# A graph kernel in fixed ticks: three PSUM banks in turn, eight load buffers, and the dense work inside the first edge pass

## The chip, the cores and the metric

The kernel runs on one core of a Trainium2 chip. The metric is the device time of one execution in microseconds (us), lower is better. Engines are TensorE (PE, with its weight loads as PEld), VectorE (DVE), ScalarE (ACT), GpSimd (POOL) and SyncE (SP), which here only issues DMAs.

## The reference, cut to what matters

```python
x = layernorm(x + L0(x, edge_attr_256, src, dst))        # x: 50000 nodes x 256
x = layernorm(x + conv2(relu(conv1(x))))                 # both over 12500 edges
# L0:   m = x[src] @ W[:256] + edge_attr_256 @ W[256:]
#       h = segment_sum(m * rsqrt(deg)[dst], dst) + bias  (destinations are sorted)
# conv: q, k, v, e = projections; alpha = softmax over the edges of one dst of q[dst].(k[src]+e)/8
#       out = segment_sum((v[src]+e) * alpha, dst) + x @ Ws + bs
```

A node that is the destination of no edge needs only the dense part: `layernorm(x1 + relu(x1 @ Ws1 + bs1) @ Ws2 + bs2)` with `x1 = layernorm(x + bias)`. The kernel computes this dense part for all 50000 nodes and overwrites the rows of nodes with edges at the end.

## The kernel before

The edges stand in 100 tiles of 127 (TILES), the nodes in 98 groups of 512 (GROUPS, 4 rows a partition). Each engine has its program written out by hand; semaphores join them. The stages in order:

1. **First edge pass**, 107 steps (EDGE_STEPS). Step `o` gathers the source and destination rows (POOL), transposes an edge tile (`g_transposes(o + 1)`), makes its messages (`messages(o)`, 12 matmuls into bank 6), sums them by destination (`g_sums(o - 1)`, one matmul whose first row carries the sum of the tile before) and normalises (`g_rows` on VectorE).
2. **Rows**: VectorE works out which tile row holds a node's sum (`m_same`, `m_gate`, `r_last`, `dst_at`).
3. **Projections of layer 1** (L1283 to L1295), 100 tiles; **softmax**; **combining pass of layer 1**, 100 tiles; then the same three of layer 2.

In a combining pass, SyncE loads a tile's value rows `c_in` (256 KB) and its broadcast row of destinations `e_row` (64 KB). POOL weighs (`weigh`, L541 and L542 into `e_rhs`), ScalarE copies the carried sum into row 0 (`carry`, L736), TensorE sums with `e_eq` (L1355), VectorE builds a later `e_eq` (L874), divides and adds (`e_z`, L1117), and in layer 2 also takes the moments for the last layernorm, whose square root ScalarE makes (`deviation`, L744) and whose result POOL scatters to `out`. `c_in` and `e_row` have EB = 4 buffers: `load_sv(t + 3)` waits until `c_z` of tile t - 1.

The **dense part** goes along as ticks. Tick `k` handles six groups at different depth: load `k + 2`, add the bias `k + 1` (POOL, L429), moments `k` (L828, L834), normalise `k - 1` (ACT, L614), transpose `k - 2` (L1156), first product `k - 3` (`h_product`, L1166 and L1169, banks 2 and 3), second product `k - 4` (`y_product`, L1183 and L1187, bank 4), normalise `k - 5`, store `k - 6`. A tick is four quarters; `quarters(start, count, i, parts)` deals `count` quarters to `parts` places, so that a step of the first pass gets three or four quarters, beginning anywhere in a tick. Of the 424 quarters 364 stand in the first edge pass, behind the edge work of each step, 8 in the rows stage, 10 in each softmax and 32 in the combining pass of layer 1:

```python
FIRST_QUARTER, LAST_QUARTER = -8, 4 * (GROUPS + 6)
IN_ROWS, IN_SOFTMAX = 8, 10
IN_COMBINE = 32
FOR_EDGES = LAST_QUARTER - 2 * IN_SOFTMAX - IN_COMBINE - IN_ROWS
```

What orders the work is thus each engine's written order and the semaphores; the DMA queues of SyncE and POOL are in order too.

## Time and profile before

| | us |
|---|---|
| median of 3 runs | 2878.2 (2871.01 to 2893.74) |
| profiled execution, its own time | 2865.69 |
| span of its instructions | 2863.9 |
| granted TensorE clock, mean | 0.891 of full speed |
| busy: PE, DVE, ACT, POOL | 2222.9, 1983.4, 1399.0, 1430.5 |

A busy share is an average over stages with different limits, so the stages are read apart. The first edge pass with its share of ticks lies from about 28 to 1201 us, the rows stage to 1230, the projections of layer 1 to 1750, softmax and combining pass to 2096, then layer 2 to the end.

### The profile page before, as it was taken

The numbers are of one execution on the slowest core, as the hardware profiler recorded it, in microseconds if no ns is written. First come the engines' busy times: TensorE is split into PE (matmuls) and PEld (weight loads), VectorE is DVE, ScalarE is ACT, GpSimd is POOL, SyncE is SP. The second block draws the span as 40 slices with busy tenths as digits, with TensorE's granted clock in tenths as the row PEclk, the third lists the DMA queues.
The fourth block names the chain that finished last, engine by engine and source line by source line (L and its number), as shares of the span: only waits on it lengthen the run. The fifth ranks groups of instructions, "written<-read, shape, count | busy, mean of one in ns | idle before, by whom it ended". The sixth has DMA issues, their size and how long they took to land. (4 is left out here: it accounts for less than half of the span.)

```text
span 2863.9 us, 46372 instructions
## 1 busy us (share of the span) xinstructions
PE 2222.9 (78%) x12226; PEld 1767.6 (62%) x12226; DVE 1983.4 (69%) x6669; ACT 1399.0 (49%) x3397; POOL 1430.5 (50%) x1510
## 2 busy tenths in 40 slices
PE   4878878778888888779999997555579999974443
PEld 3766666667666666658888886334357777751111
DVE  7777777777777777767777777665556566567776
ACT  4655655555565555546665664433333333333333
POOL 7555555544555554256666662322244444415665
PEclk9999999999999999989999999776689999975555
DMA  6454444444444444245555553555555555535554
GB/s 187 146 144 139 139 133 136 135 128 142 146 139 152 140 137 140 80 125 170 176 170 168 172 176 120 159 158 163 165 163 166 166 168 164 168 116 153 155 159 123
DMA packets 303029, 428.59 MB, mean 150 GB/s; under 512 B 47428, under 2 KB 204240, under 8 KB 302768
## 3 DMA queue, kind: packets, MB, share of 16 engines
q1 hardware_dynamic: 262768, 335.62, 37.8%
q0 software_dynamic: 40000, 90.00, 11.0%
q8 instruction: 101, 1.65, 0.2%
q14 instruction: 160, 1.31, 0.2%
HBM read 244.82 MB, written 182.53 MB: 149 GB/s over the span
## 5 line engine op out<-in xcount | busy, mean ns | idle before, releaser
L614 ACT ACTIVATE d_x<-d_x,d_rs 128x256 f32<-128x256 f32 x784 | 405.9, 589 | 199.0 <-DVE d_rs L814 199.0
L429 POOL TENSOR_TENSOR d_x<-d_x,b_all 128x1024 f32<-128x1024 f32 x98 | 237.9, 2428 | 485.3 <-DMA d_x<-in_x 485.1
L1295 PE MATMUL bank<-w_qs,e_inT 128*128 128x512 f32 (+1 forms) x1800 | 435.4, 383 | 0.0
L1355 PE MATMUL bank<-e_rhs,e_eq 128*128 128x260 f32 x400 | 211.0, 626 | 288.6 <-ACT e_rhs L736 226.1
L1187 PE MATMUL bank<-w_qs,d_hT 128*128 128x256 f32 x2352 | 376.2, 308 | 0.0
L1169 PE MATMUL bank<-d_x1T,w_qs 128*128 128x512 f32 x1176 | 368.0, 451 | 0.0
L1295 PE MATMUL bank<-w_kv,e_inT 128*128 128x512 f32 x1200 | 347.2, 424 | 0.0
L1187 PEld LDWEIGHTS bank<-w_qs,d_hT 128*128 128x128 f32 x2352 | 330.3, 204 | 10.0 <-issue 3.9
L1355 PEld LDWEIGHTS bank<-e_rhs,e_eq 128*128 128x128 f32 x400 | 91.8, 283 | 394.4 <-issue 356.1
L1295 PEld LDWEIGHTS bank<-w_qs,e_inT 128*128 128x128 f32 x1800 | 308.5, 192 | 40.6
L1210 PE MATMUL bank<-w,e_inT 128*128 128x256 f32 x1200 | 183.0, 307 | 133.7 <-ACT e_rhs L582 133.7
L623 ACT ACTIVATE d_hT<-bank 128x512 fp32r<-128x512 f32 x196 | 116.1, 592 | 345.2 <-PE bank L1169 345.2
L974 DVE TENSOR_TENSOR e_inT<-bank,e_inT 128x512 fp32r<-128x512 f32 x200 | 137.6, 688 | 205.6 <-ACT e_inT L676 205.2
L828 DVE BATCH_NORM_STATS2 d_st<-d_x 128x6 f32<-128x256 f32 x784 | 274.8, 412 | 3.6 <-issue 0.3
L1169 PEld LDWEIGHTS bank<-d_x1T,w_qs 128*128 128x128 f32 x1176 | 240.7, 205 | 57.4 <-issue 6.5
L712 ACT ACTIVATE e_sv<-bank 128x256 f32<-128x256 f32 x200 | 77.0, 385 | 392.8 <-PE bank L1295 392.8
L844 DVE SCALAR_TENSOR_TENSOR d_hT<-bank,d_hT 128x512 fp32r<-128x512 f32 x196 | 133.2, 680 | 184.3 <-ACT d_hT L623 183.9
L1210 PEld LDWEIGHTS bank<-w,e_inT 128*128 128x128 f32 x1200 | 164.0, 208 | 154.2 <-issue 154.2
L1295 PEld LDWEIGHTS bank<-w_kv,e_inT 128*128 128x128 f32 x1200 | 226.2, 189 | 42.7
L736 ACT ACTIVATE e_rhs<-bank 1x260 f32<-1x260 f32 x198 | 74.4, 376 | 314.4 <-POOL e_rhs L542 293.1
L541 POOL COPY e_rhs<-ex 128x4 f32<-128x4 f32 x200 | 37.1, 185 | 370.9 <-DMA c_in<-self_val 275.6
L432 POOL DMA_INDIRECT e_sd<-h_table,src_at x100 | 99.9, 999 | 199.3 <-PE bank L1288 189.1
(171 smaller groups left out, 4966.6 us busy)
## 6 DMA issues: line engine op xcount, KB each, us to landing
self_val<-e_sv SPq DMA_DIRECT2D x200, 256.0 KB, 2.6
c_in<-self_val SPq DMA_DIRECT2D x200, 256.0 KB, 2.8
d_x<-in_x SPq DMA_DIRECT2D x98, 512.0 KB, 5.0
out<-d_x SPq DMA_DIRECT2D x97, 512.0 KB, 3.1
e_row<-in_dst_rows SPq DMA_DIRECT2D x300, 64.0 KB, 3.6
e_attr<-in_attr SPq DMA_DIRECT2D x100, 128.0 KB
z_table<-e_sd SPq DMA_DIRECT2D x100, 128.0 KB, 4.2
z_table<-e_z SPq DMA_DIRECT2D x100, 128.0 KB, 3.6
```

Source lines behind the costliest of these rows:

```text
L429: nc.gpsimd.tensor_tensor(v, v, b0_all[:, None, :].to_broadcast([P, J, D]), ALU.add).then_inc(x_biased, 1)
L432: nc.gpsimd.indirect_dma_start(out=dst, out_offset=None, in_=table, in_offset=bass.IndirectOffsetOnAxis(ap=index, axis=0), bounds_check=ro ...
L614: last = nc.scalar.activation(v, v, ACT.Identity, bias=d_rs[:, 1, which, j:j + 1], scale=d_rs[:, 0, which, j:j + 1])
L623: nc.scalar.activation(d_hT[:, g % 2, HI, m * GROUP:(m + 1) * GROUP], H_BANK[m][:, :], ACT.Relu).then_inc(hT_hi, 1)
L828: last = nc.vector.bn_stats(d_st[:, which, j, :], d_x[:, g % DB, j * D:(j + 1) * D])
L844: nc.vector.scalar_tensor_tensor(d_hT[:, g % 2, LO, c], H_BANK[m][:, :], 0.0, d_hT[:, g % 2, HI, c].bitcast(F32), ALU.max, ALU.subtract).t ...
L974: nc.vector.tensor_tensor(e_inT[:, t % 2, LO, :], IN_BANK[t % 2][:, :], e_inT[:, t % 2, HI, :].bitcast(F32), ALU.subtract)
L1169: last = nc.tensor.matmul(H_BANK[m][:, :], w_qs[0][:, w, kk, o:o + P], d_x1T[:, g % 2, d, kk * GROUP:(kk + 1) * GROUP], start=False, stop= ...
L1187: last = nc.tensor.matmul(dst, d_hT[:, g % 2, d, at:at + P], w_qs[1][:, w, kk, D:2 * D], start=False, stop=(d, w, kk) == (HI, HI, 1))
L1210: last = nc.tensor.matmul(GM_BANK[:, 0:D], cols(e_inT[:, t % 2, d, :], kk), w0[:, w, kk, :], start=(d, w, kk) == (LO, HI, 0), stop=(d, w, ...
L1295: last = nc.tensor.matmul(out_, cols(e_inT[:, t % 2, d, :], first + kk), w[:, p, kk, col:col + width], start=False, stop=(d, p, kk) == (HI ...
L1355: nc.tensor.matmul(TOT_BANK[t % TB][:, 0:CW], e_eq[:, t % EB, :], e_rhs[:, t % EB, :], start=True, stop=True).then_inc(c_tot, 1)
```

## The change

Every tick is now whole and belongs to one step, 104 of the 106 ticks stand in the 107 steps of the first edge pass (2 stay in the rows stage, none in the softmaxes and the combining pass), and the parts of a tick stand in a fixed order around and between the parts of the edge step, a different one on each engine. The dense products no longer own their banks: banks 2 to 4 go round in the order in which the four products of a tick are made. `c_in` and `e_row` get eight buffers (CB) and are loaded up to six and seven tiles ahead; `e_sd` has no memory of its own any more and is laid over the last four buffers of `c_in`, so the fifth load of a combining pass waits for `exp_done`.

```diff
+CB = 8
+FIRST_TICK, LAST_TICK = -2, GROUPS + 6
+IN_ROWS = 8
+IN_SOFTMAX = (0, 0)
+IN_COMBINE = 0
+FOR_EDGES = LAST_TICK - (IN_ROWS + sum(IN_SOFTMAX) + IN_COMBINE) // 4
...
-        e_sd = sb("e_sd", [P, EB, 2, D])
+        c_in = sb("c_in", [P, CB, 2 * D])
+        e_sd = c_in[:, EB:CB, :].rearrange("p b (r d) -> p b r d", r=2)
-        e_row = sb("e_row", [P, EB, P], I32)
+        e_row = sb("e_row", [P, CB, P], I32)
...
-        T_BANK, H_BANK, Y_BANK = (bank[0], bank[1]), (bank[2], bank[3]), bank[4]
+        T_BANK, W_BANK = bank[0:2], bank[2:5]
...
+        def ticks(i):
+
+            n = FOR_EDGES - FIRST_TICK
+            return range(FIRST_TICK + n * i // EDGE_STEPS, FIRST_TICK + n * (i + 1) // EDGE_STEPS)
+
+
+        def h_use(g, m):
+            return W_BANK[(4 * (g + 3) + m) % 3][:, :]
+
+        def y_use(g, m):
+            return W_BANK[(4 * (g + 4) + 2 + m) % 3][:, :]
...
+                    if t == EB:
+                        sp.wait_ge(exp_done, l + 1)
+                    if t >= CB:
+                        sp.wait_ge(weighed, u - CB + 1)
+                        sp.wait_ge(c_z, u - CB + 1)
...
-                for t in range(-3, TILES + 4):
-                    if t + 3 < TILES:
-                        reused(sp, c_eq, l * TILES + t + 3, EB)
-                        load_row(t + 3)
-                    load_sv(t + 3)
+                for t in range(-7, TILES + 4):
+                    if t + 7 < TILES:
+                        reused(sp, c_eq, l * TILES + t + 7, CB)
+                        load_row((l + 1) * TILES + t + 7, t + 7)
+                    load_sv(t + 6)
...
# ScalarE
                 if q == 0:
                     deviations(k)
-                    normalise(0, k - 1, k)
+                    h_high(k - 3, 0)
+                    normalise(0, k - 1, k, range(2))
                 elif q == 1:
-                    h_high(k - 3, 0)
-                elif q == 2:
-                    normalise(1, k - 5, k)
-                else:
                     h_high(k - 3, 1)
                     x1_high(k - 2)
...
+                elif q == 2:
+                    normalise(0, k - 1, k, range(2, J))
+                else:
+                    normalise(1, k - 5, k, range(J))
+
+            for i in range(EDGE_STEPS):
+                o = FIRST_STEP + i
                 rhs(o - 1)
                 degree(o - 2)
+                for k in ticks(i):
+                    dense(k, 0)
+                    dense(k, 1)
                 g_high(o + 1)
...
+                for k in ticks(i):
+                    dense(k, 2)
+                    dense(k, 3)
...
# VectorE
+            for i in range(EDGE_STEPS):
+                o = FIRST_STEP + i
+                for k in ticks(i):
+                    dense(k, 0)
                 g_rows(o - 2)
+                if 0 <= o + 2 < TILES:
+                    dve.wait_ge(row_in[(o + 2) % CB], row_landed(o + 2))
+                    reused(dve, g_tot, o + 2, EB)
+                    equal(o + 2, o + 2).then_inc(g_eq, 1)
+                for k in ticks(i):
+                    dense(k, 1)
+                    dense(k, 2)
                 g_low(o + 1)
...
+                for k in ticks(i):
+                    dense(k, 3)
...
# TensorE, h_product and y_product
-                if g:
-                    pe.wait_ge(hT_lo, 2 * (g - 1) + m + 1)
+
+                if g >= 1 and m == 0:
+                    pe.wait_ge(hT_lo, 2 * g)
+                elif g >= 2:
+                    pe.wait_ge(y_sum, 2 * (g - 2) + 1)
...
-                if g or m:
-                    pe.wait_ge(y_sum, 2 * g + m)
+
+                if g >= 1 and m == 0:
+                    pe.wait_ge(y_sum, 2 * g)
+                elif m == 1 and g + 1 < GROUPS:
+                    pe.wait_ge(hT_lo, 2 * (g + 1) + 1)
...
+            for i in range(EDGE_STEPS):
+                o = FIRST_STEP + i
+                for k in ticks(i):
+                    dense(k, 0)
+                    dense(k, 1)
                 g_transposes(o + 1)
+                for k in ticks(i):
+                    dense(k, 2)
+                    dense(k, 3)
                 messages(o)
                 g_sums(o - 1)
```

On TensorE in the middle of the first edge pass, before (banks 5, 6 and 7 are the edge tile's transposes, messages and sums; `w_qs1` marks the second dense product, `w_qs0` the first):

```order
L1183 MATMUL bank4<-bias_mm,ones_bf 128x256
L1187 MATMUL bank4<-w_qs1,d_hT 128x256 x6
L1166 MATMUL bank2<-ones_bf,bias_mm 128x512
L1169 MATMUL bank2<-d_x1T,w_qs0 128x512 x6
L1200 MATMUL bank5<-ident,e_sd 128x128 x2
L1200 MATMUL bank5<-ident,e_attr 128x128 x2
L1210 MATMUL bank6<-w0,e_inT 128x256 x12
L1220 MATMUL bank7<-e_rhs,e_eq 128x257
```

And after, from the second half of one tick's second product to the next step's transposes:

```order
L1222 MATMUL bank3<-bias_mm,ones_bf 128x256
L1226 MATMUL bank3<-w_qs1,d_hT 128x256 x6
L1249 MATMUL bank6<-w0,e_inT 128x256 x12
L1259 MATMUL bank7<-e_rhs,e_eq 128x257
L1202 MATMUL bank4<-ones_bf,bias_mm 128x512
L1205 MATMUL bank4<-d_x1T,w_qs0 128x512 x6
L1202 MATMUL bank2<-ones_bf,bias_mm 128x512
L1205 MATMUL bank2<-d_x1T,w_qs0 128x512 x6
L1189 MATMUL bank0<-ident,d_x 128x128 x4
L1189 MATMUL bank1<-ident,d_x 128x128 x4
L1239 MATMUL bank5<-ident,c_in 128x128 x2
L1239 MATMUL bank5<-ident,e_attr 128x128 x2
```

The messages moved from right behind the edge transposes to behind both halves of the second product, and the two first products now stand together in two banks.

On VectorE in the same pass, before, one edge step's part (`e_nrm`, `e_z`, `e_inT`, `e_eq`) with the dense work ahead of it:

```order
L814 SCALAR_TENSOR_TENSOR d_rs<-d_mv,d_rs 128x8
L828 BN_STATS d_st<-d_x 128x6 x4
L834 BN_AGGR d_mv<-d_st 128x2 x4
L871 TENSOR_TENSOR d_x<-bank4,d_x 128x512
L844 SCALAR_TENSOR_TENSOR d_hT<-bank2,d_hT 128x512
L889 TENSOR_SCALAR e_nrm<-e_sd1 128x1
L890 RECIPROCAL e_nrm<-e_nrm 128x1
L891 SCALAR_TENSOR_TENSOR e_z<-bank7,e_nrm,e_sd 128x256
L863 TENSOR_TENSOR e_inT<-bank5,e_inT 128x512
L874 TENSOR_SCALAR e_eq<-e_row,dst_f 128x128
```

And after, the first half of a step:

```order
L858 BN_STATS d_st<-d_x 128x6 x4
L864 BN_AGGR d_mv<-d_st 128x2 x4
L842 RECIPROCAL d_rs<-d_dev 128x8
L844 SCALAR_TENSOR_TENSOR d_rs<-d_mv,d_rs 128x8
L874 SCALAR_TENSOR_TENSOR d_hT<-bank4,d_hT 128x512
L919 TENSOR_SCALAR e_nrm<-e_sd1 128x1
L920 RECIPROCAL e_nrm<-e_nrm 128x1
L921 SCALAR_TENSOR_TENSOR e_z<-bank7,e_nrm,c_in 128x256
L904 TENSOR_SCALAR e_eq<-e_row,dst_f 128x128
L874 SCALAR_TENSOR_TENSOR d_hT<-bank2,d_hT 128x512
L885 TENSOR_TENSOR d_x1T<-bank0,d_x1T 128x512
```

The moments now come ahead of the factors, the first `d_hT` ahead of the edge rows, and `e_inT` has moved into the second half of the step.

## Rows read from the trace of the kernel before

**Rows 1.** Busy time by stage: first edge pass, projections 1, combining pass 1, combining pass 2.

```profile
28.00:1214.00 1186.00, 949.55 (x6096) 805.17 (x6097) 876.77 (x2611) 677.54 (x1527) 613.17 (x486) 0.97 0.45 137
1245.00:1750.00 505.00, 499.46 (x2897) 415.79 (x2895) 363.01 (x1188) 305.36 (x797) 321.48 (x291) 0.99 0.54 167
...
1795.00:2096.00 301.00, 175.69 (x575) 120.31 (x573) 183.17 (x847) 110.62 (x286) 79.91 (x195) 0.70 0.57 163
...
2570.00:2863.00 293.00, 117.49 (x196) 48.62 (x194) 208.47 (x1086) 107.79 (x298) 174.93 (x292) 0.50 0.49 147
```

The columns are the window and its length, busy time of PE, PEld, DVE, ACT and POOL, the granted clock, the DMA share and GB/s.

**Rows 2.** Waits in the first edge pass, 28 to 1214 us: total, times, longest.

```profile
PE bank L1210 <- ACT e_rhs L582: 133.7, 98, 5.3
```

**Rows 3.** Timeline of TensorE over one step of the first pass: start, us, operation.

```profile
600.79 1.67 PE L1210 MATMUL bank<-w,e_inT 128*128 128x256 f32 x12 [0.27 <-ACT e_rhs L582]
603.57 0.67 PE L1220 MATMUL bank<-e_rhs,e_eq 128*128 128x257 f32 x2 [1.11 <-DVE e_z L891]
604.08 0.38 PE L1166 MATMUL bank<-ones_bf,bias_mm 128*128 128x512 bf16 x1
...
605.70 1.04 PE L1156 MATMUL bank<-ident,d_x 128*128 128x128 f32 x8
607.41 0.28 PE L1183 MATMUL bank<-bias_mm,ones_bf 128*128 128x256 bf16 x1 [0.67 <-DVE d_hT L844]
...
609.09 0.39 PE L1166 MATMUL bank<-ones_bf,bias_mm 128*128 128x512 bf16 x1
...
613.18 0.38 PE L1200 MATMUL bank<-ident,e_sd 128*128 128x128 f32 x2
```

**Rows 4.** Timeline of VectorE in that step; the page's DMA issues, us to landing last.

```profile
600.85 1.41 DVE L828 BATCH_NORM_STATS2 d_st<-d_x 128x6 f32<-128x256 f32 x4
...
d_x<-in_x SPq DMA_DIRECT2D x98, 512.0 KB, 5.0
```

**Rows 5.** Timeline, a VectorE and a GpSimd instruction that overlap in the first pass.

```profile
666.62 2.29 DVE L874 TENSOR_SCALAR e_eq<-e_row,dst_f 128x128 f32<-128x128 int32 x1
...
666.45 2.38 POOL L429 TENSOR_TENSOR d_x<-d_x,b_all 128x1024 f32<-128x1024 f32 x1 [6.80 <-DMA d_x<-in_x]
```

**Rows 6.** Timeline, VectorE at both ends of the rows stage.

```profile
1201.59 0.28 DVE L925 TENSOR_TENSOR m_same<-m_dst 100x128 f32<-100x128 int32 x1
...
1230.32 0.25 DVE L962 TENSOR_SCALAR dst_at<-bank 128x100 int32<-128x100 f32 x1
```

**Rows 7.** Timeline, VectorE at the start of the two softmaxes.

```profile
1750.11 0.39 DVE L1044 MEMSET alpha<- 1x400 f32 x1
...
2546.84 0.39 DVE L1044 MEMSET alpha<- 1x400 f32 x1
```

**Rows 8.** `e_z` in combining passes 1 and 2: ns min/median/max, first and last start.

```profile
L1117 DVE SCALAR_TENSOR_TENSOR e_z<-bank,e_nrm,c_in x400: 268/276/285, 1794.7 to 2095.8; 128x64 f32<-128x64 f32 x134
...
L1117 DVE SCALAR_TENSOR_TENSOR e_z<-bank,e_nrm,c_in x400: 269/276/285, 2567.9 to 2847.4; 128x64 f32<-128x64 f32 x134
```

**Rows 9.** Waits in combining pass 1, 1795 to 2096 us.

```profile
POOL e_rhs L541 <- DMA c_in<-self_val: 194.1, 85, 4.6
```

**Rows 10.** Timeline in the middle of combining pass 2: a load and its user.

```profile
2704.84 0.32 SPq L389 DMA_DIRECT2D c_in<-self_val  x1
...
2707.47 0.18 POOL L541 COPY e_rhs<-ex 128x4 f32<-128x4 f32 x1 [0.77 <-DMA c_in<-self_val]
```

**Rows 11.** Timeline at the start of combining pass 2, where the first loads have landed.

```profile
2568.77 0.38 ACT L736 ACTIVATE e_rhs<-bank 1x260 f32<-1x260 f32 x1 [1.45 <-PE bank L1355]
...
2570.59 0.38 ACT L736 ACTIVATE e_rhs<-bank 1x260 f32<-1x260 f32 x1 [1.44 <-PE bank L1355]
...
2574.87 0.86 DVE L1117 SCALAR_TENSOR_TENSOR e_z<-bank,e_nrm,c_in 128x64 f32<-128x64 f32 x4
...
2576.98 0.85 DVE L1117 SCALAR_TENSOR_TENSOR e_z<-bank,e_nrm,c_in 128x64 f32<-128x64 f32 x4
```

**Rows 12.** Busy time and DMA in a window where SyncE issues loads without waiting.

```profile
2560.00:2564.00 4.00, 0.93 (x4) 0.62 (x4) 2.94 (x8) 0.32 (x1) 0.00 (x0) 0.50 0.91 226
```

158 lines of the change are left out of this document (68 added, 90 removed).

## The prediction

> **What bounds the kernel now.** I read the busy time by stage first, since each stage has its own limit [rows 1]. In the first edge pass TensorE is busy 949.55 of 1186 us and VectorE 876.77: both near, neither full, at a clock of 0.97. So it is a stage of waits between in-order engines. In projections 1 TensorE is busy 499.46 of 505 us: full, and the change doesn't touch it nor projections 2. In the two combining passes nobody is full, the clock is down at 0.70 and 0.50, and the limit must be a chain.
>
> Next, what ends the waits. In the first pass TensorE's largest is for ScalarE, 133.7 us in 98 waits ahead of the messages [rows 2]: `messages(o)` needs the bank that `rhs(o - 1)` empties, and ScalarE has `rhs` behind the whole dense part of the step before. One step in order of time shows four waits of TensorE: 0.27 us ahead of the messages, 1.11 ahead of the sum (for `e_z`), 0.67 ahead of a second product (for `d_hT`), and some 0.7 more ahead of the next, since the 609.09 product ends about 610.8 and the 613.18 transposes follow a second product of 1.7 [rows 3]. In combining pass 1 POOL waits 194.1 us for `c_in` [rows 9]; in pass 2 SyncE issues a load at 2704.84 and POOL takes it up as it lands, at 2707.47, 2.6 us later [rows 10]. The load of tile t + 3 is issued when `c_z` of tile t - 1 is done, and ScalarE's `deviation`, on which VectorE waits two tiles on, stands behind the `carry` of that load's tile, so the landing is part of the loop.
>
> **The change part by part.** The sum is made against the profiled execution, 2865.69 us (span 2863.9); the median of the runs is 12.5 us above it, and I add that at the end.
>
> *First edge pass.* TensorE's own work for a whole tick and an edge step, by starts in [rows 3]: a first product 605.70 - 604.08 = 1.62, twice 3.24; transposes 1.04; half a second product 609.09 - 607.41 = 1.68, twice 3.36; edge transposes about 0.45 (613.18 is one pair of the two, 0.38 with overlap); messages 1.65; the sum about 0.5 of its 0.67. Together 10.2 us. VectorE's: 876.77 us over 91 ticks and 100 tiles [rows 1]; scaled by the tick count, 104/91, which counts the tiles' share too high, 1002 us, or 9.6 a step. So TensorE is the bound if no wait closes a loop.
>
> I follow the new order from the start T of a step. TensorE: both first products to T+3.2, x1 transposes to 4.3, edge transposes to 4.7, second products to 8.1, messages to 9.7, sum to 10.2. VectorE starts its step some 0.5 us later, since its last moments (1.41 for the statistics [rows 4] and 0.3) come behind TensorE's second product of the step before: moments to T+2.2, factors 2.5, first `d_hT` 3.2, edge rows and `e_eq` 4.2, second `d_hT` 5.0, `d_x1T` 6.3, first half of `d_x` 7.2, `e_inT` 7.8, second half 8.9, moments 10.6. The waits of TensorE: the first product needs `d_x1T` and the second `d_hT` of the step before, done 4 us ago; messages need `rhs`, which ScalarE now does first in a step; the sum needs `e_z` of this step, T+4. New is one within the tick: the last quarter of the products takes the bank of the first, so it waits for the first `d_hT`, T+3.2, where TensorE comes to it at T+6.4. All four waits of today fall in slack. SyncE is passed by nothing: loads and stores keep their order, once a step. I take 10.5 a step, 3% above the sum, since VectorE runs at 95% beside it; the bounds are 10.2 and 13.2, today's step with a whole tick (600.79 to 613.18 and the pair of transposes).
>
> The end of the pass: whole ticks begin about 60 us in (group 0 reaches its second product there in both kernels), ticks 4 to 99 are 96 x 10.5 = 1008, three steps without a tick 4.5 each, the last two partial ones 12, VectorE's tail 2.5: 1096. Before it was 1201.6 [rows 6]. **-106 us** (10.2: -134; 13.2: +154), though 13 more ticks stand in it.
>
> *Rows stage.* 1201.6 to 1230.3 us [rows 6], with two ticks between VectorE's steps. The two left there hold one normalise, one factor and one store. Less two times VectorE's 9.6 that is 9.5; I put the chain alone, short VectorE instructions and three transposes, at 10. **-19** (-12 to -21).
>
> *Softmax.* From the mask to the first `e_z` it is 1794.7 - 1750.1 = 44.6 us in layer 1 with ten quarters, 2567.9 - 2546.8 = 21.1 in layer 2 with the last group's [rows 7, 8]. Both without: 18. **-30** (-23 to -33). The fifth load now waits for `exp_done`, about where the first `weigh` starts; four tiles lie loaded then, 7 us of work, against a landing of 3. It costs nothing, at worst a landing, 3 us twice.
>
> *Combining pass 1.* 301.1 us of starts for 99.75 tiles, 3.02 a tile [rows 8]. With loads issued 6 tiles ahead the landing leaves the loop. Next is the carry: ScalarE's copy to ScalarE's copy with nothing else to wait for took 2570.59 - 2568.77 = 1.82 us, at half clock [rows 11]; without dense products the clock will be half here too. VectorE's 183.17 us with 8 ticks in it [rows 1] stay below that. But a tile moves 448 KB (256 + 64 + 128), 0.459 MB: at 1.82 us 252 GB/s, where the window with unhindered issue shows 226 at a share of 0.91, so some 248 when full [rows 12]. The two limits fall together; I take 1.95 (bounds 1.82 and 2.4, the mean of full-rate and today's). 8 ticks also go. **-107** (-120 to -62).
>
> *Combining pass 2.* (2847.4 - 2567.9)/99.75 = 2.80 a tile [rows 8]. Free of loads VectorE's period is 2.11 [rows 11]; POOL is busy 174.93 us, 1.75 a tile, with gaps about 2.0 [rows 1]; the carry takes 1.82. A tile needs 204 GB/s at 2.25. I take 2.25, because VectorE and POOL both near their sum disturb each other (bounds 2.11 and 2.6). **-55** (-69 to -20).
>
> Sum: -106 - 19 - 30 - 107 - 55 = -317. 2865.7 - 317 = 2549, on the scale of the runs' median **2561 us**.
>
> **A rule weighed against it.** A VectorE compare that takes 0.28 us elsewhere took 2.29 us at 666.62, while POOL's bias add ran from 666.45 to 668.83 [rows 5]: it began inside that instruction and ended with it. By this row one such meeting costs up to 2.1 us of VectorE. The Trainium skill, page "SBUF — State Buffer", section "Who interferes with whom", states that VectorE in a two-port mode, or with two SBUF inputs, and a GpSimd instruction exclude each other for the whole instruction, the later one blocking; the trace agrees, with 2.29 us. By the page each tick's bias is a danger to `e_eq` and the factors; it makes the first rival below.
>
> **The rivals.**
>
> *The bias add falls on `e_eq` or the factors in each tick.* It may now, because order and period are fixed: what meets once meets always. The load of tick k is issued as soon as ScalarE's last normalise is done, about T-0.5, and lands 5.0 us later [rows 4], so POOL adds from T+4.7 to T+7; `e_eq` stands at T+4. The margin is 0.6 us. If it is missed, VectorE's 9.6 becomes 11.5 and the bound: 96 x 1.0 more, 2561 + 96 = 2657. For it: the narrow margin. Against: a later VectorE pushes the other way only once.
>
> *The combining passes stay with the DMAs.* If eight buffers only lengthen the queue, since the rate is at its end or the landing grows with it, both stay at 2.6: 65 + 35 = 100 more, 2661. For it the 0.91 share [rows 12]; against it 163 and 147 GB/s in these passes today at shares of 0.57 and 0.49 [rows 1], which leaves near half of the engines' time.
>
> *The order of the tick does nothing.* Then steps stay at 13.2: 96 x 2.7 = 260 more, 2821. For it: two engines at 95% in order rarely run clear of each other. Against: no wait found above is tight.
>
> *Slower: the clock.* If the pass, now in one rhythm, let the granted clock fall to 0.50 as in combining pass 2 [rows 1], TensorE's 10.2 a step would be up to 20.4, 9.9 over the forecast's. With 33% of the 96 steps in that state, 317/(96 x 9.9), all is lost, and with two thirds it ends at 2561 + 64 x 9.9 = 3195 us. Against it: 0.97 with the waits there today and 0.99 where TensorE is full [rows 1].
>
> **How the numbers follow.** The forecast with its bounds (2505 to 2615) has 0.68; the bias rival 0.12; the DMA rival 0.10; the idle order 0.05; something between that and today 0.03; the clock 0.02. The range reaches over the first two rivals' times and the low bounds of steps and passes: 2500 to 2665. A change within 1% is what a measurement here can't tell from none. Faster by over 1%: 0.95; within 1%: 0.03; slower: 0.02.
>
> **What would show it.** In the changed kernel's profile: the first pass ends near 1096 us with TensorE busy over 93% and the wait for `e_rhs` gone; POOL's bias outside `e_eq` (if not, many of that group take up to 2.3 us as in [rows 5]); the rows stage near 10 us; the softmaxes 18; `e_z` spaced at 1.95 and 2.25 us, with POOL no longer waiting for `c_in`, and in pass 1 the DMA share over 0.8. The forecast is wrong if a wait of TensorE of 1 us or more comes back in each step, or if `c_in` still ends POOL's waits.

## The result, and the profile after

| | before | after |
|---|---|---|
| median of the runs, us | 2883.03 (2871.01 to 2893.74, 4 runs) | **2426.82** (2425.36 to 2429.28, 4 runs) |
| profiled execution, its own time, us | 2865.69 | 2426.79 |
| span, us | 2863.9 | 2425.0 |
| granted TensorE clock, mean | 0.891 | 0.898 |

The ratio is 0.842, with a 95% interval of 0.838 to 0.846. The change takes 16% off. The forecast of 2561 had the direction and missed the size by 134 us, and the time lies below its range of 2500 to 2665.

The busy time by stage of the changed kernel, its stretches laid to the same places as in [rows 1]; the columns are those of [rows 1]:

```profile
28.00:1000.00 972.00, 965.75 (x6599) 851.89 (x6696) 896.95 (x2852) 753.86 (x1673) 628.23 (x489) 1.00 0.56 176
...
1022.00:1528.00 506.00, 499.93 (x2853) 417.11 (x2904) 359.80 (x1189) 306.06 (x798) 320.29 (x291) 0.99 0.54 167
1550.00:1745.00 195.00, 129.22 (x247) 58.87 (x249) 139.36 (x693) 71.10 (x206) 84.98 (x200) 0.52 0.78 236
...
2185.00:2425.00 240.00, 120.74 (x202) 50.19 (x200) 208.71 (x1101) 108.25 (x302) 178.55 (x300) 0.50 0.61 179
```

TensorE is busy 965.75 of 972 us in the first pass, so its own work is now the length of that pass. The projections are as before. One step of the first pass on TensorE, from the first `h_product` of a tick to that of the next (compare [rows 3]):

```profile
501.37 1.76 PE L1205 MATMUL bank<-d_x1T,w_qs 128*128 128x512 f32 x6
502.98 0.39 PE L1202 MATMUL bank<-ones_bf,bias_mm 128*128 128x512 bf16 x1
...
504.61 1.03 PE L1189 MATMUL bank<-ident,d_x 128*128 128x128 f32 x8
505.48 0.38 PE L1239 MATMUL bank<-ident,c_in 128*128 128x128 f32 x2
...
505.92 0.27 PE L1222 MATMUL bank<-bias_mm,ones_bf 128*128 128x256 bf16 x1
...
509.23 1.60 PE L1249 MATMUL bank<-w,e_inT 128*128 128x256 f32 x12
510.67 0.59 PE L1259 MATMUL bank<-e_rhs,e_eq 128*128 128x257 f32 x2
511.13 1.76 PE L1205 MATMUL bank<-d_x1T,w_qs 128*128 128x512 f32 x6
```

No row has a wait in brackets. Read by starts, first products take 3.24 us, x1 transposes 0.87, edge transposes 0.44, second products 3.31, messages 1.44, the sum 0.46: 9.76 us. The durations in the second column are longer than the distance to the next start, because in the record the end of one group lies over the beginning of the next (501.37 + 1.76 is 503.13, the next row starts at 502.98).

The combining passes by the starts of `e_z` (as [rows 8]), passes 1 and 2:

```profile
L1150 DVE SCALAR_TENSOR_TENSOR e_z<-bank,e_nrm,c_in x400: 266/272/285, 1545.5 to 1721.8; 128x64 f32<-128x64 f32 x134
...
L1150 DVE SCALAR_TENSOR_TENSOR e_z<-bank,e_nrm,c_in x400: 267/270/318, 2190.4 to 2409.7; 128x64 f32<-128x64 f32 x134
```

That is 176.3/99.75 = 1.77 us a tile and 219.3/99.75 = 2.20. ScalarE's carry in the middle of pass 1 goes in the same beat, 1.78, and waits for TensorE each time:

```profile
1640.72 0.38 ACT L766 ACTIVATE e_rhs<-bank 1x260 f32<-1x260 f32 x1 [1.10 <-PE bank L1394]
...
1642.50 0.38 ACT L766 ACTIVATE e_rhs<-bank 1x260 f32<-1x260 f32 x1 [1.09 <-PE bank L1394]
...
1644.28 0.38 ACT L766 ACTIVATE e_rhs<-bank 1x260 f32<-1x260 f32 x1 [1.10 <-PE bank L1394]
```

The time by stages, taken from one profiled execution of each kernel; this is the table to which all that follows refers:

| stage | before | after | forecast change | measured change |
|---|---|---|---|---|
| end of the first pass | 1201.6 | 1000.7 | -106 | **-200.9** |
| rows stage | 28.7 | 8.0 | -19 | -20.7 |
| the two softmaxes | 65.7 | 36.7 | -30 | -29.0 |
| `e_z` in combining pass 1 | 301.1 | 176.3 | -107 | **-124.8** |
| `e_z` in combining pass 2 | 279.5 | 219.3 | -55 | -60.2 |
| all the rest | | | 0 | -3.3 |
| sum | | | -317 | -438.9 |

### The profile page after: what moved, and what is told of

Its sections match the earlier page's. It is cut to its first block, busy times and chain, and to the rows that moved or that the text cites. A ratio compares the mean times of both kernels' runs of the same rounds, so it can differ in the third digit from the quotient of the medians.

```text
span 2425.0 us, 46169 instructions
## 1 busy us (share of the span) xinstructions
PE 2144.2 (88%) x12039; PEld 1711.6 (71%) x12226; DVE 1916.0 (79%) x6669; ACT 1400.2 (58%) x3395; POOL 1432.0 (59%) x1510
## 3 DMA queue, kind: packets, MB, share of 16 engines
q0 software_dynamic: 40000, 90.00, 13.2%
q8 instruction: 101, 1.65, 0.3%
## 4 chain that ended last, share of the span: by engine, by line
PE 74%; DVE 11%; issue 8%; ACT 3%; DMA 1%; POOL 1%; SPq 0%; DVEq 0%; POOLq 0%; ACTq 0%
PE bank L1334 19%; PE bank L1205 12%; PE bank L1226 11%; PE bank L1249 6%; PE bank L1394 5%; PE bank L1189 4%; DVE e_z L1150 3%; PE bank L1322 3%; PE bank L1331 3%; PE bank L1351 3%; ACT e_inT L706 3%; PE bank L1222 2%; PE bank L1239 2%; DVE e_st L1157 2%; PE bank L1259 2%
## 5 line engine op out<-in xcount | busy, mean ns | idle before, releaser
L1394 PE MATMUL bank<-e_rhs,e_eq 128*128 128x260 f32 x400 | 241.1, 706 | 159.3 <-DVE e_z L1150 94.4
L455 POOL TENSOR_TENSOR d_x<-d_x,b_all 128x1024 f32<-128x1024 f32 x98 | 235.5, 2403 | 193.6 <-DMA d_x<-in_x 193.2
L1226 PE MATMUL bank<-w_qs,d_hT 128*128 128x256 f32 x2352 | 338.3, 294 | 0.0
L1205 PE MATMUL bank<-d_x1T,w_qs 128*128 128x512 f32 x1176 | 333.3, 429 | 0.0
L1226 PEld LDWEIGHTS bank<-w_qs,d_hT 128*128 128x128 f32 x2352 | 305.1, 190 | 1.1
L458 POOL DMA_INDIRECT c_in<-h_table,src_at x100 | 99.8, 998 | 201.5 <-PE bank L1327 189.1
L458 POOL DMA_INDIRECT c_in<-z_table,src_at x100 | 101.2, 1012 | 182.2 <-PE bank L1327 84.5
L1150 DVE SCALAR_TENSOR_TENSOR e_z<-bank,e_nrm,c_in 128x64 f32<-128x64 f32 x800 | 169.9, 272 | 0.2
L1021 DVE BATCH_NORM_STATS2 e_st<-c_in 128x6 f32<-128x256 f32 x200 | 75.3, 418 | 116.1 <-POOL c_in L546 116.1
L1249 PE MATMUL bank<-w,e_inT 128*128 128x256 f32 x1200 | 162.6, 286 | 0.0
L901 DVE TENSOR_TENSOR d_x<-bank,d_x 128x512 f32<-128x512 f32 x196 | 135.2, 690 | 34.2 <-PE bank L1226 33.9
```

The costliest lines, as they stand in the source:

```text
L455: nc.gpsimd.tensor_tensor(v, v, b0_all[:, None, :].to_broadcast([P, J, D]), ALU.add).then_inc(x_biased, 1)
L458: nc.gpsimd.indirect_dma_start(out=dst, out_offset=None, in_=table, in_offset=bass.IndirectOffsetOnAxis(ap=index, axis=0), bounds_check=ro ...
L901: nc.vector.tensor_tensor(d_x[:, g % DB, c], y_use(g, m), d_x[:, g % DB, c], ALU.add).then_inc(y_sum, 1)
L1150: last = nc.vector.scalar_tensor_tensor(e_z[:, b, c], tot[:, c], e_nrm[:, h:h + 1], c_in[:, t % CB, c], ALU.mult, ALU.add)
L1205: last = nc.tensor.matmul(h_use(g, m), w_qs[0][:, w, kk, o:o + P], d_x1T[:, g % 2, d, kk * GROUP:(kk + 1) * GROUP], start=False, stop=(d, ...
L1226: last = nc.tensor.matmul(dst, d_hT[:, g % 2, d, at:at + P], w_qs[1][:, w, kk, D:2 * D], start=False, stop=(d, w, kk) == (HI, HI, 1))
```

## The experiments

The times below are medians of the runs; the ratios are to runs of the kernel before on the same chip, with 95% intervals. "The changed kernel" stands for 2426.8 us.

### Parts of the change undone

**Load depth.** Lookahead and reuse distance of the combining loads as before, eight buffers kept:

```diff
-                    if t >= CB:
-                        sp.wait_ge(weighed, u - CB + 1)
-                        sp.wait_ge(c_z, u - CB + 1)
+                    reused(sp, weighed, u, EB)
+                    reused(sp, c_z, u, EB)
...
-                    if t + 7 < TILES:
-                        reused(sp, c_eq, l * TILES + t + 7, CB)
-                        load_row((l + 1) * TILES + t + 7, t + 7)
-                    load_sv(t + 6)
+                    if 0 <= t + 3 < TILES:
+                        reused(sp, c_eq, l * TILES + t + 3, EB)
+                        load_row((l + 1) * TILES + t + 3, t + 3)
+                    load_sv(t + 3)
```

> The changed kernel, but in the two combining passes the row of destinations and the tile of self_val are again loaded three tiles ahead and each waits for the buffer of four tiles before; all else, the eight buffers among it, stands. Theory A (the landing of a load is part of the loop, and depth takes it out): combining pass 1 goes from 1.77 back to 2.5 to 2.8 us a tile, pass 2 from 2.20 to about 2.8, so the time is 130 to 160 us above the changed kernel's 2427: 2557 to 2587. Rival B (the passes gained from the missing dense ticks and not from depth): pass 1 stays near 1.8 and pass 2, which had no ticks before either, near 2.2: within 15 us of 2427.

Measured 2593.5, ratio 0.899 (0.894 to 0.904): 167 us over the changed kernel. By starts of `e_z`, pass 1 takes 277.7/99.75 = 2.78 us a tile and pass 2 280.9/99.75 = 2.82. Theory A holds, a little beyond its upper end, since the first pass ended 7 us later too. The waits of combining pass 1 in this kernel, total, times, longest:

```profile
ACT e_rhs L765 <- POOL e_rhs L567: 205.0, 95, 2.9
POOL e_rhs L566 <- DMA c_in<-self_val: 187.8, 88, 4.3
...
DVE e_eq L903 <- DMA e_row<-in_dst_rows: 124.4, 55, 3.0
```

POOL waits for the landing, and ScalarE for POOL: this is [rows 9] come back, without any dense tick in the pass.

**Where the ticks stand.**

```diff
-IN_SOFTMAX = (0, 0)
-IN_COMBINE = 0
+IN_SOFTMAX = (10, 10)
+IN_COMBINE = 32
```

> The changed kernel with the dense ticks dealt out as before: 10 quarters in each softmax, 32 in combining pass 1, so 15 ticks fewer in the first edge pass; order of a step, banks and load depth as changed. Theory A (the fixed order makes a step with a tick 9.76 us, and a tick costs the first pass only TensorE's own 7.9 us of it, where in a combining pass with its own chain at 1.77 us a tile it would partly hide): the first pass ends 13 x 7.4 = 96 us plus the two of the second layer's softmax, some 110, earlier; rows stage same; the softmaxes get 26 and 3 us back; pass 1 of combining gets 8 ticks at 7 to 12 us each, 55 to 100, less at a higher clock. Sum within 40 us of 2427. Rival B (it is the place of the ticks that gave the gain): 2500 or more.

Measured 2433.9, ratio 0.844 (0.840 to 0.848): 7 us more, no difference to speak of. The first pass ends 86 us earlier (915.0) with 13 ticks less, 6.6 us each, where some 110 were expected. That is given back: rows stage 19.3 (27.3 us instead of 8.0, as it now holds two full ticks), softmax 1 24.5 (42.8 instead of 18.3), combining pass 1 44.4 (220.7 instead of 176.3), 5.6 us for each of its eight ticks. Theory A for the time. In the new order the place of the ticks is not where the time went.

**The same question from the other side**, on the kernel before, in its old order:

```diff
-IN_ROWS, IN_SOFTMAX = 8, 10
-IN_COMBINE = 32
+IN_ROWS, IN_SOFTMAX = 8, 0
+IN_COMBINE = 0
```

> The kernel before with all dense quarters but the eight of the rows stage in the first edge pass; old order, old banks, four buffers. Theory A (a step in the old order costs its 12.4 us where a whole tick stands in it): the first pass lasts about 96 x 12.4 + 60 = 1250 to 1310 us, 50 to 110 more, the rows stage stays, the first softmax gives back 26, the second 3, combining pass 1 goes to pass 2's 2.8 us a tile, 22 less: 2883 + 0 to 60. Rival B (concentrating the ticks is itself the gain, since they fill waits): the first pass grows by less than 40 us, and the time is 2830 to 2870.

Measured 2910.0, ratio 1.009 (1.006 to 1.013): slower by 0.9%, little but clear of the interval, theory A. The first pass ends at 1295.4 and combining pass 1 takes 279.6 us. So of the 124.8 us that pass 1 gained, 301.1 - 279.6 = 21.5 belong to the absent ticks and 103.3 to the load depth; the first experiment gives 101.4 for the depth (277.7 - 176.3).

**The banks**, in the new order:

```diff
-            return W_BANK[(4 * (g + 3) + m) % 3][:, :]
+            return bank[2 + m][:, :]
...
-            return W_BANK[(4 * (g + 4) + 2 + m) % 3][:, :]
+            return bank[4][:, :]
```

with the waits of before.

> The changed kernel with the banks of before for the dense products (two of their own for the first products, one for both second products), in the new order. Theory A (the three banks in turn are what lets the second product's second half start at once): it now waits in every tick for VectorE's addition out of the one bank, some 0.8 to 1.0 us, while nothing stands between: 98 x 0.9 = 88 us more, 2515. Rival B (TensorE's wait falls in the overlap with other queued work or VectorE is early): under 20 us more, up to 2447.

Measured 2690.1, ratio 0.931 (0.925 to 0.937): 263 us over the changed kernel, three times what theory A said. The wait is the one it named, but it is twice as long, 1.92 us a tick instead of 0.9. TensorE's waits in the first pass, and one step of it:

```profile
PE bank L1218 <- DVE d_x L901: 184.4, 96, 3.0
```

```profile
606.88 0.95 PE L1222 MATMUL bank<-w_qs,d_hT 128*128 128x256 f32 x6
610.04 0.37 PE L1218 MATMUL bank<-bias_mm,ones_bf 128*128 128x256 bf16 x1 [2.21 <-DVE d_x L901]
610.06 1.63 PE L1222 MATMUL bank<-w_qs,d_hT 128*128 128x256 f32 x6
```

The product after the wait takes 1.63 us for what took 0.95 before it: the granted clock was 1.00 from 600 to 608 us and 0.75 from 608 to 612. VectorE is late because its `d_hT` and `d_x1T` stand ahead of that addition, and in this step its compare met POOL's bias add:

```profile
605.61 1.89 DVE L904 TENSOR_SCALAR e_eq<-e_row,dst_f 128x128 f32<-128x128 int32 x1
```

```profile
605.03 2.39 POOL L455 TENSOR_TENSOR d_x<-d_x,b_all 128x1024 f32<-128x1024 f32 x1 [5.61 <-DMA d_x<-in_x]
```

In this kernel's first pass the compares take 791 ns in the mean against a median of 278, in the changed one 345. 99 x 0.51 = 51 us of VectorE's time went into such meetings.

**The banks in the old order**, on the kernel of 2910.0 us above (before, all ticks in the first pass):

```diff
-        T_BANK, H_BANK, Y_BANK = (bank[0], bank[1]), (bank[2], bank[3]), bank[4]
+        T_BANK, W_BANK = (bank[0], bank[1]), bank[2:5]
...
+        def h_use(g, m):
+            return W_BANK[(4 * (g + 3) + 1 + 2 * m) % 3][:, :]
+
+        def y_use(g, m):
+            return W_BANK[(4 * (g + 4) + 2 * m) % 3][:, :]
```

> The kernel before with all quarters in the first pass (the fourth experiment, 2910 us), and in addition the three banks in turn, in its old order. Theory A (the order of the step makes the gain, the banks only serve it): of TensorE's waits in that kernel the 19.5 us for d_x and a part of the 53.0 for d_hT go, the 123.5 for e_rhs stay: 2865 to 2910. Rival B (the banks make the gain by themselves): 2750 or less.

Measured 2887.6, ratio 1.003 (0.999 to 1.006): 22 us less than without. The intervals of the two ratios touch, so the size is rough, but rival B's 2750 is far off. Theory A: the banks are worth some 20 us in the old order and 263 in the new, where the products of a kind follow each other. They serve the order.

**Whole ticks**, on that kernel in turn: the quarters of a tick are dealt out four in a row, and nothing else changes.

```diff
-                for k, q in quarters(FIRST_QUARTER, FOR_EDGES - FIRST_QUARTER, i, EDGE_STEPS):
+                for k, q in whole_ticks(i):
```

> The sixth experiment's kernel (before, all quarters in the first pass, three banks in turn, old order within a tick, 2888 us), with the quarters dealt out four in a row, a whole tick or none to a step, instead of 3.9 quarters a step that cut the tick at another place in each step. Theory A (whole ticks at a fixed place are what removes the waits): TensorE's 141 us of waits for e_rhs fall by half or more, 2700 to 2800. Rival B (the waits come from the edge work standing ahead of the whole tick on ScalarE and VectorE, and from the order of the tick's parts): 2860 to 2900.

Measured 2735.8, ratio 0.949 (0.944 to 0.954): 152 us less. It lies inside what A gave for the time, but not by A's way: the wait for `e_rhs` is still there, 109.7 us in 96 waits, from 141.1 in 97. What went are the waits for `d_hT` (51.3 us in 74 waits before, 3.0 in 3 now), and the longest for `e_rhs` (4.7 us before, 2.7 now). In the profiled executions the pass got 134 us shorter (1276.3 to 1142.1), and TensorE's waits fell by 87 of that (206.7 to 119.8). The granted clock went from 0.97 to 1.00 as well (windows from 28 to 1220 and from 28 to 1000 us); what that is worth was not measured apart. The step is a steady 11.10 us, 9.99 of work and one wait of 1.11.

```profile
601.75 1.67 PE L1222 MATMUL bank<-w,e_inT 128*128 128x256 f32 x12 [1.11 <-ACT e_rhs L594]
...
612.85 1.42 PE L1222 MATMUL bank<-w,e_inT 128*128 128x256 f32 x10 [1.11 <-ACT e_rhs L594]
```

**The edge work between the parts of the tick.** In the changed kernel it is put ahead of the tick again on TensorE, ScalarE and VectorE (TensorE shown):

```diff
-                for k in ticks(i):
-                    dense(k, 0)
-                    dense(k, 1)
                 g_transposes(o + 1)
-                for k in ticks(i):
-                    dense(k, 2)
-                    dense(k, 3)
                 messages(o)
                 g_sums(o - 1)
+                for k in ticks(i):
+                    for q in range(4):
+                        dense(k, q)
```

> The changed kernel, but on ScalarE, VectorE and TensorE the edge step's work stands ahead of the tick, as before, and not between its parts; within the tick the new order, whole ticks, banks and load depth as changed. Theory A (the interleaving is what takes the waits away): the messages again wait for rhs behind ScalarE's dense part, 1.3 us a step as in the kernel before, and VectorE's second d_hT comes no earlier: 2540 to 2700. Rival B (the order within the tick, both first products and then both second ones, is enough): within 20 us of 2427.

Measured 2633.8, ratio 0.913 (0.909 to 0.917): 207 us over the changed kernel, theory A. The messages wait for `rhs` again, 0.99 us a step, and the sums for `e_z`. TensorE's waits in its first pass:

```profile
PE bank L1245 <- ACT e_rhs L608: 93.6, 95, 5.7
PE bank L1255 <- DVE e_z L921: 59.0, 81, 3.5
```

This kernel and the one before it both have whole ticks, banks in turn and the edge work ahead of the tick; they differ in the order within the tick (and in the load depth, which moved the end of the first pass by 7 us in the first experiment). The first instruction behind the first pass, with the old order within the tick and with the new one:

```profile
L937 DVE TENSOR_TENSOR m_same<-m_dst x2: 258/275/292, 1142.1 to 1142.7; 100x128 f32<-100x128 int32 x2
...
L954 DVE TENSOR_TENSOR m_same<-m_dst x2: 260/276/293, 1206.4 to 1207.0; 100x128 f32<-100x128 int32 x2
```

So the new order within the tick, by itself, makes the pass 64 us longer. It pays only with the edge work between its parts.

**ScalarE alone out of its place.**

```diff
-                rhs(o - 1)
-                degree(o - 2)
                 for k in ticks(i):
                     dense(k, 0)
                     dense(k, 1)
+                rhs(o - 1)
+                degree(o - 2)
                 g_high(o + 1)
```

> The changed kernel, but ScalarE empties the message bank, copies the carry and takes the degree's root behind the first half of a tick instead of ahead of it (some 5.5 us later in the step). Theory A (ScalarE's place for these is part of what the new order gains): VectorE's e_z, which waits for the carry, and all behind it move back by up to 3 us, no slack is left for that in a step in which VectorE is busy 9.0 of 9.76 us, and a step takes 0.5 to 2 us more: 2475 to 2620. Rival B (VectorE's whole step only moves later against TensorE's, since nothing that TensorE needs comes within 3 us of it): within 15 us of 2427.

Measured 2655.7, ratio 0.922 (0.919 to 0.926): 229 us more, beyond A's upper end; the pass ends at 1224.5. Three small instructions, moved behind half a tick on one engine, cost half of all that the change brought. The waits of that pass:

```profile
DVE e_nrm L919 <- ACT e_sd L620: 268.7, 98, 3.6
PEld bank L1202 <- DVE d_x1T L885: 143.2, 93, 4.1
```

VectorE stands still 2.7 us a step for the degree's root, and TensorE then waits for what VectorE makes behind it. VectorE has less than that to give: it is busy 896.95 of 972 us in the changed kernel, which leaves some 0.8 us a step.

**TensorE alone**, messages 3.3 us earlier in the step:

```diff
                 g_transposes(o + 1)
+                messages(o)
                 for k in ticks(i):
                     dense(k, 2)
                     dense(k, 3)
-                messages(o)
```

> The changed kernel with TensorE's messages directly behind the edge transposes, ahead of the second products, 3.3 us earlier in the step. Theory A (TensorE has no wait in the step with more than 3 us to spare, its own order is of no account): what the messages need, the copy out of their bank by ScalarE 0.3 us before the step and VectorE's e_inT of the step before, is long done: within 10 us of 2427. Rival B (the order in TensorE's queue is the gain): the second products, now later, make VectorE's additions and statistics late for the next step: 2450 or more.

Measured 2436.6 (2429.7 to 2443.0), ratio 0.845 (0.841 to 0.849): 10 us more, theory A just so. Most steps stay at 9.77 us (502.75 to 512.52). Waits of 9.1 us for `d_x1T` have come in, and in the profiled execution the pass ends 15 us later; the rest of those 15 I can't place.

### What bounds the changed kernel

**Less work for TensorE in a step.**

```diff
-                for d, w in PASSES:
+                for d, w in PASSES[1:]:
...
-                                                start=(d, w, kk) == (LO, HI, 0), stop=(d, w, kk) == (HI, HI, 3))
+                                                start=(d, w, kk) == (HI, LO, 0), stop=(d, w, kk) == (HI, HI, 3))
```

> The changed kernel without the low-high pass of the messages, 4 of their 12 matmuls, so that the messages lose a part of their precision: TensorE has 0.48 us less to do in each of the 100 edge steps (a third of 509.23 to 510.67). Theory A (TensorE's own pitch of 9.76 us is the only bound of a step): the step falls to 9.28 and the time by 46 us, to 2381. Rival B (VectorE or a chain stands close behind, as the forecast had it with 9.6 and a margin): the step falls by less than 0.2 us, 2410 or more.

Measured 2382.3, ratio 0.827 (0.824 to 0.830): 44.5 us less, of 46 expected. TensorE is still the bound with the shorter step of 9.28 us (500.38 to 509.66): it is busy 915.47 of 922.

```profile
28.00:950.00 922.00, 915.47 (x6171) 800.30 (x6268) 881.07 (x2835) 740.44 (x1668) 628.14 (x490) 1.00 0.59 185
```

VectorE, at 881.07 of 922, is busy nearly all the time and yet never ends TensorE's wait in a usual step. This settles the size: the pass has one bound and takes that engine's work.

**The bias add moved within the step.**

```diff
-                    store_y(k - 6)
                     if k + 2 >= 4:
                         load_x(k + 2)
+                    store_y(k - 6)
```

> The changed kernel, but SyncE issues a tick's load of d_x ahead of the store of y, so that it no longer waits for ScalarE's last normalise; the load lands some 5 us earlier in the step and GpSimd's bias add moves with it. Theory A (a bias add that meets a VectorE instruction with two inputs in SBUF meets it in each tick): a VectorE instruction of 0.3 to 1.4 us grows by up to 2.1 us in most steps, VectorE's 9.0 us a step become 10 to 11 and the bound: 2450 to 2560. Rival B (GpSimd takes the add when its gathers allow, outside those instructions): within 10 us of 2427.

Measured 2429.4, ratio 0.843 (0.840 to 0.846): the same, rival B. POOL's waits for the load fall from 193.2 to 15.7 us, and an add starts 4.5 us ahead of its step's `e_eq` (504.06 against 508.54):

```profile
504.06 2.40 POOL L455 TENSOR_TENSOR d_x<-d_x,b_all 128x1024 f32<-128x1024 f32 x1
```

```profile
508.54 0.28 DVE L904 TENSOR_SCALAR e_eq<-e_row,dst_f 128x128 f32<-128x128 int32 x1
```

What they lie over here, VectorE's statistics with one SBUF operand, is not stretched in this step (1.40 and 1.37 us).

**The clock in combining pass 1.**

```diff
                                          start=True, stop=True).then_inc(c_tot, 1)
+                        if l == 0:
+                            for _ in range(2):
+                                nc.tensor.matmul(bank[0][:, :], ones_bf[:, 0:P], ones_bf[:, :], start=True, stop=True)
```

> The changed kernel with two matmuls of 512 bf16 columns into an unused bank behind each sum of combining pass 1; nothing reads them. They keep TensorE busy where it is idle 0.6 us a tile. Theory A (the carry through TensorE at half clock sets the 1.77 us a tile, as the copies of ScalarE 1.78 us apart say): the granted clock of the pass rises from 0.52 and the tile goes to VectorE's 1.47 us, which the second experiment showed between its ticks at a higher clock: 2397 to 2405. Rival B (the DMA engines at 236 GB/s and a share of 0.78 hold the pass): the tile stays at 1.7 or more, 2420 to 2430, or grows if the clock stays low and the added matmuls lengthen the chain.

Measured 2406.7, ratio 0.835 (0.831 to 0.839); 2405.9 to 2409.1 against the changed kernel's 2425.4 to 2429.3, 0.8% less: the ranges lie apart, and the time is just above theory A's 2397 to 2405. The same 150 us of pass 1, first the changed kernel, then this one:

```profile
1550.00:1700.00 150.00, 101.41 (x169) 42.35 (x169) 115.56 (x590) 58.13 (x170) 64.35 (x170) 0.50 0.85 255
```

```profile
1550.00:1700.00 150.00, 108.22 (x381) 48.22 (x387) 132.07 (x681) 73.97 (x195) 70.81 (x187) 0.99 0.90 286
```

With work that nobody reads the granted clock goes from 0.50 to 0.99 and the tile from 1.77 to 153.5/99.75 = 1.54 us. The two matmuls of a sum went from 1.20 us to 0.68 (first the changed kernel, then this one):

```profile
1641.20 1.20 PE L1394 MATMUL bank<-e_rhs,e_eq 128*128 128x260 f32 x2 [0.57 <-issue]
...
1642.80 0.68 PE L1394 MATMUL bank<-e_rhs,e_eq 128*128 128x260 f32 x2
```

The carry at half clock was the limit, not the DMA engines, which now move 286 GB/s. They may be near theirs: the tile stopped at 1.54 and not at 1.47, POOL still waits 66.2 us for `c_in`, and ScalarE now waits 37.1 us for the store of `e_o`.

**VectorE in combining pass 2.** The denominator's addition goes to ScalarE:

```diff
-                        nc.vector.tensor_scalar(e_nrm[:, 0:H], tot[:, D:CW], SOFTMAX_EPS, None, ALU.add).then_inc(c_step, 1)
...
+                    nc.scalar.activation(c_nrm[:, t % EB, :], TOT_BANK[t % TB][:, D:CW], ACT.Identity, bias=sm_eps[:, 0:1]).then_inc(g_deg, 1)
```

> The changed kernel, but the sum of the softmax's denominator and its epsilon is made by ScalarE behind its carry, into four buffers, instead of by VectorE, in both combining passes. Theory A (VectorE's in-order work is the bound of combining pass 2): its 2.20 us a tile fall by the instruction's 0.11 to 0.16 us, pass 1 stays at the carry's 1.77: 2411 to 2416. Rival B (pass 2 is bound by the loop through carry, sum and the buffers of the totals): no change, 2424 to 2430, or slower by ScalarE's 0.3 us if its copy now comes later.

Measured 2428.7, ratio 0.843 (0.839 to 0.847): no change, theory A missed. Pass 2 takes 217.9/99.75 = 2.18 us a tile instead of 2.20. The instruction is gone, but its 0.1 us turned into a gap of VectorE between the statistics and the next reciprocal, behind which the trace names no releaser:

```profile
2301.68 0.18 DVE L1171 BATCH_NORM_AGGREGATE e_mv<-e_st 128x2 f32<-128x6 f32 x1
...
2301.98 0.16 DVE L1144 RECIPROCAL e_rs<-e_dev 128x1 f32<-128x1 f32 x1
```

Rival B is not shown by this either. TensorE's sums wait for `e_z` (88.3 us in 90 waits up to 2400, 94.4 in 95 in the whole pass of the changed kernel), which points at VectorE's chain of dependent instructions rather than at their busy time; no run shows that. What exactly sets 2.18 stays open.

**Both together.**

> The last two together, as a version that may beat both kernels. If both theories A hold: pass 1 at 1.35 to 1.5 us a tile and pass 2 at 2.05 to 2.10: 2380 to 2395. If the DMA engines hold pass 1 in place of the carry: 2405 to 2416.

Measured 2404.5 (2402.2 to 2414.9), ratio 0.835 (0.832 to 0.838). It lies between the two sums expected, by half a microsecond from the upper one: pass 1 takes 150.2/99.75 = 1.51 us a tile, just above its range, and pass 2 again 217.6/99.75 = 2.18. It can't be told from the kernel with the added matmuls alone. Both are faster than the changed kernel by 0.8 to 0.9%, with ranges that lie apart from its own.

## Why the prediction was right, and where it was not

The direction held, and TensorE as the bound of the first pass, and the terms for the rows stage, the softmaxes and combining pass 2. The step that failed is the length of a step in the first edge pass, forecast at 10.5 us and measured at 9.76; a smaller one is the tile of combining pass 1. Point by point:

*The first pass: the failed step.* The text said "I take 10.5 a step, 3% above the sum", the sum being 10.2. Measured is 9.76, and no margin, and the pass gained 200.9 us where the forecast had 106. Two errors lie in it. The first is in how 10.2 was read, 42 us over 96 steps. For the transposes I took the recorded duration of [rows 3] (1.04), and for the messages 1.65, about their recorded 1.67, where the distance from start to start is what a full queue costs: 0.87 and 1.44. The other terms were read by starts and add less than 0.1. The kernel before shows it where the next matmul follows at once; this is its TensorE at another step:

```profile
117.59 1.03 PE L1156 MATMUL bank<-ident,d_x 128*128 128x128 f32 x8
118.46 0.38 PE L1200 MATMUL bank<-ident,e_sd 128*128 128x128 f32 x2
118.68 0.38 PE L1200 MATMUL bank<-ident,e_attr 128*128 128x128 f32 x2
```

Eight transposes recorded at 1.03 us cost 0.87. The Trainium skill, page "TensorE: Matmul & The Clock Gate", section "Back-to-back issue gap", gives the gap of an isolated matmul of N columns at full clock as about N / 2.4 + 2.5 ns, 216 ns for 512 columns; an estimate from it for the seven of a first product is 1.51 us. The trace has 1.62 by starts (half of 3.24), and 1.76 as the recorded duration of six of them, so the starts are the nearer of its two columns, by little. For a stream of weight loads and matmuls the same section gives about 131 ns a matmul, by which seven would take 0.92 us, an estimate; this trace does not agree, with 0.23 us each.

The second error is the margin, 29 us: 3% for "VectorE runs at 95% beside it". VectorE's share was sized well (896.95/972 = 92%, and 96% in the run with fewer messages), but a neighbour that is nearly full cost nothing here, as its results come microseconds before they are used. Together 96 x (10.5 - 9.76) = 71 us of the 95. The upper bound of 13.2 has the first slip too: by starts today's step is 12.39 + 0.44 = 12.8 us.

*The ends of the first pass.* Group 0 reaches its second product at 54.7 us, not "about 60": 5 us. The remaining 19 are steps without a tick, put at 4.5 us each where TensorE's edge work is 2.34, and the last, partial ones: I took 28 us for all that and it was 9. This split is rough, as the last ticks have no edge step beside them and take some 7.5 us (979.62 to 987.09) instead of 9.76.

*The order of the step.* The walk through it was right where it said that "all four waits of today fall in slack", and too simple in why. Whole ticks alone, in the old order, leave the wait for `rhs` at 1.11 us a step. The new order within the tick with the edge work ahead of it leaves 0.99. The new order with ScalarE's `rhs` first and the parts interleaved removes it, and the banks in turn are needed for that order. Whether interleaving would do it with the old order of the tick was not run. In a chain from 2883 to 2427, each link but the last a run: all ticks in the first pass +27, banks -22, whole ticks -152, load depth -167 (measured on the changed kernel), and the rest, order within the tick with the interleaving, -142. The last is a difference, but the ends of the first pass split it: the new order within the tick alone +64 (1142.1 to 1206.4), the edge work between its parts -206 (1206.4 to 1000.7). The prediction priced neither apart.

*Rows stage and softmaxes*, -19 and -30 forecast, -20.7 and -29.0 measured: right. The rows stage takes 8.0 us where 10 were put, the softmaxes 18.3 and 18.4 where 18 were.

*Combining pass 1.* The bound that the text puts first, "the carry ... 1.82 us, at half clock", was right, and the tile takes 1.77. It was then raised to 1.95 because of "some 248 when full" for the DMA engines. That step was wrong: scaling 226 GB/s at a share of 0.91 in a window of 4 us [rows 12] gave no ceiling, as 286 GB/s at 0.90 with the added matmuls shows. 0.18 us x 99.75 = 18 us.

*Combining pass 2.* 2.25 against 2.20: 5 us. VectorE as the bound fits the waits, but taking 0.1 us of its work away changed nothing, so the closeness of the number shows less than it seems to. The 0.14 us above its period of 2.11 were put down to VectorE and POOL disturbing each other; how much of that is so was not tested.

*The offset of the runs.* I added 12.5 us, by which the median of the runs of before lay above its profiled execution. After the change the two agree within 0.1 us (2426.82 and 2426.79). Runs of the kernel before range over 23 us, those after over 4. A sum of measured stages belongs to its own execution; the offset of one kernel is not that of another. That was the last 12.5 of the 134: 95 + 18 + 5 + 12.5, and 4 in the small terms.

*The rivals.* The bias add did not fall on `e_eq` in each step: in the step shown of the changed kernel it starts at 506.67, T+5.3 (forecast T+4.7), and `e_eq` at 505.60, T+4.2 (forecast T+4). Over the pass the compares take 345 ns in the mean against a median of 278, the longest 2.6 us, so some three did meet it. That the danger was real is shown by two neighbours. The kernel with banks of its own pays 51 us of VectorE's time for it. With ScalarE's work late, it hits the factors in this step, and TensorE waits 2.15 us behind it:

```profile
610.01 2.36 DVE L844 SCALAR_TENSOR_TENSOR d_rs<-d_mv,d_rs 128x8 f32<-128x8 f32 x1
```

```profile
610.00 2.35 POOL L455 TENSOR_TENSOR d_x<-d_x,b_all 128x1024 f32<-128x1024 f32 x1 [2.20 <-DMA d_x<-in_x]
```

```profile
613.12 0.27 PE L1222 MATMUL bank<-bias_mm,ones_bf 128*128 128x256 bf16 x1 [2.15 <-DVE d_hT L874]
```

0.17 us of work took 2.36, as long as the add beside it. By the rule weighed in the prediction (the Trainium skill, page "SBUF — State Buffer", section "Who interferes with whom") a VectorE instruction with two SBUF inputs and a GpSimd instruction that reads SBUF contend for one lock. The trace agrees, with these 2.36 us. But "what meets once meets always" did not hold: the median of `d_rs` in that pass is 167 ns over 100 instructions, its mean 360, so it is some nine meetings. The DMA rival, the idle order and the clock did not come; POOL still waits 86.9 us for `c_in` in pass 1, in 83 waits. The prediction had named just that as a sign of being wrong; it was no good sign, since the added matmuls show that the carry set the tile while those waits stood.

## What to carry to other kernels

When several in-order engines share a pass, write down the order of one whole period on every engine, whole units to a period, and give each consumer its input microseconds ahead: here two engines at 99% and 92% then ran beside each other without loss, and the period was the plain sum of the fuller one. Try an order as a whole: one half of this one, the new order within the tick without the interleaving, made the pass 64 us longer. For the sum take distances between starts in a stretch without waits, not recorded durations of matmuls, and add no margin for an engine whose results are early. Where a chain through TensorE sets a stage and the clock stands at half, check whether work that nobody reads pays for itself: here two matmuls a tile gave 0.23 us a tile.

## What the runs showed of the hardware

- A sum of TensorE in combining pass 1 has its two matmuls recorded at 1.20 us at a granted clock of 0.50 and 0.68 at 0.99. What TensorE did ahead of either level differs only by the two added matmuls.
- After a wait of TensorE of 2.21 us in the kernel with banks of its own the granted clock was lower for a while, and the matmuls there took 1.63 us instead of 0.95. So such a wait can cost more than its length: 184 us of them made the pass 264 us longer, though how much of the other 80 is the clock was not measured apart. The windows around that wait, columns as in [rows 1]:

```profile
600.00:608.00 8.00, 7.83 (x52) 6.57 (x51) 7.79 (x25) 5.36 (x13) 2.82 (x2) 1.00 0.62 189
608.00:612.00 4.00, 1.96 (x10) 1.90 (x11) 2.49 (x5) 2.31 (x5) 3.08 (x4) 0.75 0.42 135
612.00:616.00 4.00, 4.00 (x25) 3.69 (x25) 2.68 (x10) 0.93 (x4) 0.56 (x1) 0.82 0.92 270
616.00:622.00 6.00, 5.43 (x37) 4.48 (x35) 5.72 (x18) 4.23 (x10) 4.46 (x3) 1.00 0.16 50
```

- The DMA engines sustained 286 GB/s over 150 us at a busy share of 0.90, and 226 at 0.91 in a window of 4 us of the kernel before [rows 12]. The share of busy time says little about how much more they can move.
